# V's block sums outside the scored window: spread by DMA and weighed by GpSimd, in a fused attention and expert kernel

### What does this kernel compute?

```python
x = L0_attn_x                                   # (8, 1024, 512) f32
xn = _layernorm(x, axis=-1)
x = x + attn(xn, Wq, bq, Wk, bk, Wv, bv) + ffn(xn, w_router, w_gate, w_up, w_down)

# attn: H = 16 heads, D = 32, s = 1024
q = (x @ Wq.T + bq).reshape(b, H, s, D)         # k and v in the same way
mask = (j >= i - 128) & (j < i + 128)
scores = jnp.where(mask, qk, 0.0) * scale       # outside the mask the score is 0, not -inf
out = softmax(scores) @ v
# ffn: top-1 of 32 experts with a capacity, silu(g) * u, gate; rejected tokens add only xt
```

### Which lines change?

The sums outside the window are no longer broadcast by four products per half. One product per quarter gives them as 8 rows of 128 (one row for each query block), ScalarE copies them to `far_tiles`, the sync engine stores these 4 KB to DRAM (`outside`) and reads four rows of 128 back to all 128 partitions of `far_e`, once for each half (`far_spread`). GpSimd multiplies `far_e` with `e_out` right ahead of `normalize`; VectorE keeps only the reciprocals and the add. The block sums and their turn are done at steps 0 and 1 (before: steps 2 and 3), the new product at step 2. On the sync engine the store and the first spread stand at step 4 behind K's last moves, the second spread at step 6 behind V's store; V's fetch is put behind that spread.

```diff
     out_half_rows = out.rearrange("b s (h e) -> (b s h) e", h=2)
     xn_rows = nc.dram_tensor("xn_rows", [TOK, E], F32, kind="Internal").ap()
     v_rows = nc.dram_tensor("v_rows", [TOK, E], F32, kind="Internal").ap()
+    outside = nc.dram_tensor("outside", [2, S // P * P], F32, kind="Internal").ap()
     slot_table = nc.dram_tensor("slot_table", [SLOTS, 2], F32, kind="Internal").ap()
 
     def window(T):
...
         rden = sb1("rden", [P, 2, NT, QH])
         n_out = sb1("n_out", [P, NT, QH])
         far_rows = sb1("far_rows", [2 * NT, 2, P], F32R)
+        far_tiles = sb1("far_tiles", [NT, P])
         far_pick_r = sb1("far_pick_r", [2 * NT, NT], F32R)
         ao = sb1("ao", [P, NT, E])
         stage_v = sb1("stage_v", [P, TPQ, E])
...
         s_turned = [sem("s_turned_act"), sem("s_turned_dve")]
         s_pv, s_att = sem("s_pv"), sem("s_att")
         s_vsum, s_vsplit, s_vturn, s_frow = sem("s_vsum"), sem("s_vsplit"), sem("s_vturn"), sem("s_frow")
-        s_far, s_fare, s_dsum, s_den, s_fin, s_add, s_norm = (sem(n) for n in (
-            "s_far", "s_fare", "s_dsum", "s_den", "s_fin", "s_add", "s_norm"))
+        s_outside, s_spread = sem("s_outside"), sem("s_spread")
+        s_far, s_ftile, s_fare, s_dsum, s_den, s_fin, s_add, s_norm = (sem(n) for n in (
+            "s_far", "s_ftile", "s_fare", "s_dsum", "s_den", "s_fin", "s_add", "s_norm"))
         s_store = [sem(f"s_store{i}") for i in range(NT)]
 
         s_tabin, s_tabturn, s_token = sem("s_tabin"), sem("s_tabturn"), sem("s_token")
...
 
             def route_turn(q):
                 w.wait_ge(s_logT, q + 1)
-                if q >= 2:
-                    w.wait_ge(s_fare, 2 * (q - 2) + 2)
+                w.wait_ge(s_frow, q)
                 for t in range(TPQ):
                     m = e.transpose(p_misc[:, t * 2 * NX:(t + 1) * 2 * NX], logitT[:, t * P:(t + 1) * P],
                                     ident[0:2 * NX, 0:2 * NX])
...
             def place(q):
                 new = q % 2
                 w.wait_ge(s_route, ROUTE * q + R_HOT + TPQ - 1)
-                if q:
-                    w.wait_ge(s_frow, q)
+                w.wait_ge(s_ftile, q)
                 for t in range(TPQ):
                     terms = ([(ones_bf, seen[:, 1 - new, :])] if q else []) + \
                         [(ones_bf, onehot[:, u, :]) for u in range(t)] + [(tri, onehot[:, t, :])]
...
 
             def far_sums(q):
                 w.wait_ge(s_v[q % 2], 16 * QH * (q // 2 + 1))
-                w.wait_ge(s_route, ROUTE * min(q + 1, NQ - 1) + R_LOGIT)
-                w.wait_ge(s_add, 2 * q)
+                w.wait_ge(s_logT, min(q + 1, NQ - 1) + 1)
+                w.wait_ge(s_add, 2 * q - 1)
                 for t in range(NT):
                     for g in range(QH):
                         cols_g = slice(g * D, (g + 1) * D)
...
                                      start=jj == 0, stop=jj == nj - 1, skip_group_check=True)
                 m.then_inc(s_pv, 1)
 
-            def far_part(s):
-                q, T = divmod(s, NT)
-                h, t0 = s // 4, (T // 4) * 4
+            def far_part(q):
                 w.wait_ge(s_frow, q + 1)
                 w.wait_ge(s_pick, 1)
-                if T < 4:
-                    w.wait_ge(s_route, ROUTE * min(q + 1, NQ - 1) + R_POS + TPQ - 1)
-                else:
-                    w.wait_ge(s_logT, min(q + 2, NQ - 1) + 1)
-                    w.wait_ge(s_add, 2 * q + 1)
-                for t in range(4):
-                    m = e.matmul(p_misc[:, t * P:(t + 1) * P],
-                                 far_pick_r[:, t0 + t:t0 + t + 1].broadcast_to([2 * NT, P]), far_rows[:, q % 2, :],
-                                 start=True, stop=True)
-                m.then_inc(s_far, 1)
+                w.wait_ge(s_route, ROUTE * min(q + 1, NQ - 1) + R_LOGIT)
+                w.wait_ge(s_add, 2 * q)
+                e.matmul(p_misc[0:NT, 0:P], far_pick_r[:], far_rows[:, q % 2, :], start=True,
+                         stop=True).then_inc(s_far, 1)
 
             def finish(s):
                 q, T = divmod(s, NT)
                 h = s // 4
                 w.wait_ge(s_att, h + 1)
-                w.wait_ge(s_fare, h + 1)
                 if T >= 4:
+                    w.wait_ge(s_frow, min(q + 1, NQ - 1) + 1)
                     w.wait_ge(s_route, ROUTE * min(q + 2, NQ - 1) + R_LOGIT)
+                else:
+                    w.wait_ge(s_ftile, q + 1)
+                    w.wait_ge(s_route, ROUTE * min(q + 1, NQ - 1) + R_POS + TPQ - 1)
                 for t in range(4):
                     m = e.transpose(p_misc[:, t * P:(t + 1) * P], attT[:, t * P:(t + 1) * P], ident[:])
                 m.then_inc(s_fin, 1)
...
                 if more:
                     scores(s + 1, 0)
                     scores(s + 1, 1)
+                if T == 1 and q < NQ:
+                    far_sums_turn(q)
                 chunk(q, T, 0)
                 chunk(q, T, 1)
                 if T == 7 and q + 2 < NQ:
...
                     router_products(q + 1)
                 if T == 1 and ahead:
                     route_turn(q + 1)
-                if T == 3 and q < NQ:
-                    far_sums_turn(q)
+                if T == 2 and q < NQ:
+                    far_part(q)
                 if T == 4 and ahead:
                     place(q + 1)
                 turn_probs(s, 0)
...
                     scores(s + 1, 3)
                 turn_probs(s, 1)
                 weigh_pair(s)
-                if T == 0 and q > 0 or T == 4:
-                    far_part(s - 1)
                 if T == 1 and q > 0 or T == 5:
                     finish(s - 2)
-                if T == 2 and q < NQ:
+                if T == 0 and q < NQ:
                     far_sums(q)
                 turn_probs(s, 2)
 
...
                 w.wait_ge(s_vturn, q + 1)
                 e.activation(far_rows[:, q % 2, :], p_misc[0:2 * NT, 0:P], ACT.Copy).then_inc(s_frow, 1)
 
+            def far_tiles_out(q):
+                w.wait_ge(s_far, q + 1)
+                w.wait_ge(s_outside, 16 * q)
+                e.activation(far_tiles[:], p_misc[0:NT, 0:P], ACT.Copy).then_inc(s_ftile, 1)
+
             def exps(s, pair):
                 q, T = divmod(s, NT)
                 par = q % 2
...
             def step(s):
                 q, T = divmod(s, NT)
                 ahead, more = q + 1 < NQ, s + 1 < NS
+                if T == 1 and q < NQ:
+                    far_rows_out(q)
                 if T == 7 and q + 2 < NQ:
                     x_hi((q + 2) * TPQ)
                 if T == 2 and ahead:
...
                     stage_out(q + 1, 1, 3)
                 if T == 0 and ahead:
                     logits_out(q + 1)
-                if T == 3 and q < NQ:
-                    far_rows_out(q)
                 if T == 7 and q + 2 < NQ:
                     x_hi((q + 2) * TPQ + 1)
                 if T < 3 and ahead:
                     stage_out(q + 1, T // 2, 2 * (T % 2) + 1)
+                if T == 2 and q < NQ:
+                    far_tiles_out(q)
                 turned(s, 0)
                 if more:
                     exps(s + 1, 0)
...
                     w.wait_ge(s_pv, turn_list[n - PR][0] + 1)
                 e.tensor_copy(probT[:, n % PR, :], p_turn[:, n % 2, :]).then_inc(s_turned[1], 1)
 
-            def far_weigh(s):
+            def reciprocals(s):
                 q, T = divmod(s, NT)
                 h, par, t0 = s // 4, q % 2, (T // 4) * 4
                 four = slice(t0, t0 + 4)
-                eo = tg(e_out[:, par, four, :])
-                w.wait_ge(s_far, h + 1)
-                w.wait_ge(s_eout, s + 1)
                 w.wait_ge(s_norm, 4 * h)
-                e.tensor_tensor(cols(far_e[:]), cols(p_misc[:]), wide(eo), ALU.mult).then_inc(s_fare, 1)
                 w.wait_ge(s_dsum, 2 * h + 2)
                 e.reciprocal(tg(rden[:, par, four, :]), tg(den[:, par, four, :])).then_inc(s_den, 1)
 
...
                     masked(s + 1, 0)
                     masked(s + 1, 1)
                 if T == 1 and q > 0 or T == 5:
-                    far_weigh(s - 2)
+                    reciprocals(s - 2)
                 if T == 7 and q + 2 < NQ:
                     x_lo((q + 2) * TPQ)
                 if T == 2 and ahead:
...
                     turned(s)
                 if T == 1 and q > 0 or T == 5:
                     far_add(s - 2)
-                if T == 2 and q < NQ:
+                if T == 0 and q < NQ:
                     far_split(q)
 
             def table_out():
...
                 dst = qn[:].rearrange("p (g t) c -> p g t c", g=QH)
                 e.tensor_copy(dst[:, :, cut, :], src[:, :, cut, :]).then_inc(s_copy, 1)
 
+            def far_weigh(s):
+                q, T = divmod(s, NT)
+                h, par, t0 = s // 4, q % 2, (T // 4) * 4
+                w.wait_ge(s_spread, 16 * (h + 1))
+                w.wait_ge(s_eout, s + 1)
```

(27 more changed lines are left out.)

### What does the profiler show before the change?

How to read it: one execution, slowest core, us unless ns; L and a number is a source line. 1 busy time by engine, 2 the same in 40 slices (tenths; PEclk the granted TensorE clock), 3 DMA queues, 4 the chain that set the end, 5 groups by cost and what they waited for, 6 DMA issues and landing times.

```text
span 2285.3 us, 57844 instructions
## 1 busy us (share of the span) xinstructions
PE 2212.4 (97%) x21428; PEld 1974.3 (86%) x21428; DVE 1598.8 (70%) x4180; ACT 1487.7 (65%) x4300; POOL 1402.2 (61%) x1859
## 2 busy tenths in 40 slices
PE   5999999999999999999999999989999999999998
PEld 5888888888888888888888888878898988989897
DVE  4788778888788878888788777875555555454543
ACT  2778777777778777777787777874444444444442
POOL 5556665666666675576566566567565656565654
PEclk8999999999999999999999999999999999999999
DMA  5555655655565575566466557458565655656562
GB/s 165 122 136 125 147 140 130 146 135 131 131 154 123 132 158 132 123 146 145 126 154 135 126 132 160 116 144 234 171 199 171 190 178 187 182 178 187 170 197 47
DMA packets 341256, 342.98 MB, mean 150 GB/s; under 512 B 168725, under 2 KB 235331, under 8 KB 338928
## 3 DMA queue, kind: packets, MB, share of 16 engines
q1 hardware_dynamic: 309232, 288.97, 46.0%
q0 software_dynamic: 31744, 50.32, 11.6%
HBM read 158.77 MB, written 88.23 MB: 108 GB/s over the span
## 4 chain that ended last, share of the span: by engine, by line
PE 75%; DVE 8%; SPq 6%; issue 4%; DMA 3%; ACT 2%; POOL 1%; POOLq 0%; DVEq 0%; ACTq 0%
PE p_proj L321 11%; PE p_score L553 10%; PE p_turn L553 10%; PE p_turn L410 9%; PE p_proj L585 8%; PE p_proj L331 7%; SPq L1427 6%; PE p_score L396 5%; PE p_att L431 5%; DVE prob L963 4%; PE p_att L576 3%; DMA q_land<-stage 2%; PE p_misc L530 2%; DMA out_x<-res 2%; DVE xt L881 1%
## 5 line engine op out<-in xcount | busy, mean ns | idle before, releaser
L963 DVE CUSTOM_DVE_ANT_0 prob<-p_score,mask 128x384 f32<-128x384 f32 x768 | 577.0, 830 | 151.3 <-PE p_score L396 148.9
L684 ACT ACTIVATE prob<-prob,neg_max 128x384 f32<-128x384 f32 (+1 forms) x1024 | 595.1, 582 | 16.6
L410 PE MATMUL p_turn<-ident,prob 128*128 128x128 f32 x2816 | 430.6, 277 | 16.3 <-ACT probT L698 10.0
L321 PE MATMUL p_proj<-xt,wt 128*128 128x256 f32 x3072 | 402.4, 287 | 9.8 <-DVE xt L881 7.8
L321 PEld LDWEIGHTS p_proj<-xt,wt 128*128 128x128 f32 x3072 | 393.0, 194 | 17.2 <-issue 17.2
L410 PEld LDWEIGHTS p_turn<-ident,prob 128*128 128x128 f32 x2816 | 329.3, 141 | 47.7 <-ACT probT L698 12.5
L396 PE MATMUL p_score<-ks,qn 96*128 96x384 f32 (+1 forms) x1024 | 342.0, 390 | 19.8 <-DVE row_max L963 17.3
L698 ACT ACTIVATE probT<-p_turn 128x512 f32<-128x512 f32 x448 | 262.0, 585 | 131.7 <-PE p_turn L410 131.3
L1228 POOL CAST stage<-stage 128x256 fp32r<-128x256 f32 x256 | 103.3, 404 | 275.5 <-ACT stage L653 274.1
L1241 POOL CAST qn<-q_land 96x1024 fp32r<-96x1024 f32 x128 | 259.8, 2031 | 0.0
L396 PEld LDWEIGHTS p_score<-ks,qn 96*128 96x128 f32 x1024 | 169.3, 191 | 75.5 <-DVE row_max L963 68.5
(11 more groups left out here) (157 smaller groups left out, 4212.2 us busy)
## 6 DMA issues: line engine op xcount, KB each, us to landing
q_land<-stage SPq DMA_DIRECT2D x512, 64.0 KB, 2.1
ks<-stage SPq DMA_DIRECT2D x512, 64.0 KB
wraw_first<-in_L_ffn_w_gate SPq DMA_DIRECT2D x32, 1024.0 KB, 8.9
res<-in_L_attn_x SPq DMA_DIRECT2D x64, 256.0 KB, 3.1
out_x<-res SPq DMA_DIRECT2D x64, 256.0 KB, 2.9
xn_rows<-xn SPq DMA_DIRECT2D x64, 256.0 KB, 3.1
q_land<-q_land SPq DMA_DIRECT2D x32, 512.0 KB, 4.3
ks<-ks SPq DMA_DIRECT2D x32, 512.0 KB, 4.4
```

The source lines that it names most:

```text
L321: m = e.matmul(p_proj[:, r, 0:QT], wt[:, which, a, k, f * P:(f + 1) * P], xt[:, b, k, :], start=i == 0, stop=i == 3 * KT - 1)
L410: m = e.transpose(p_turn[:, n % 2, g * P:(g + 1) * P], prob[:, (s * QH + g) % SR, jj * P:(jj + 1) * P], ident[:])
L684: a = e.activation(prob[:, slot, 0:wd], prob[:, slot, 0:wd], ACT.Exp, bias=neg_max[:, par, T, g:g + 1], scale=SCALE, accum_out=row_sum[:, ...
L963: e.tensor_tensor_reduce(prob[:, slot, 0:CH * wd].rearrange("p (t c) -> p c t", c=CH), p_score[:, g % 2, 0:CH * wd].rearrange("p (c t) -> ...
```

### What were the times without the change?

| | |
|---|---|
| time, median of 3 | 2288.13 us (2282.76 to 2290.46) |
| the profiled execution: time, span | 2287.46 us, 2285.3 us |
| TensorE (PE) busy | 2212.4 us, 97% |
| VectorE (DVE) busy | 1598.8 us, 70% |
| ScalarE (ACT) busy | 1487.7 us, 65% |
| GpSimd (POOL) busy | 1402.2 us, 61% |
| chain that ended last | PE 75%, DVE 8%, SP queue 6%, issue 4%, DMA 3% |
| granted TensorE clock, mean | 0.99 |
| far weighing on DVE (L984), in all | 64 times, median 685 ns |
| far add on DVE (L992), in all | 64 times, median 675 ns |
| normalizing on POOL (L1272), in all | 256 times, median 398 ns; idle before it, waiting for the far add, 139.0 us |

### Did it help?

Run time went up by 8.1%.

The changed kernel takes 2472.02 us (median of 4 runs, 2469.71 to 2477.07) against 2287.03 us (4 runs, 2282.76 to 2290.46). The ratio is 1.0815, 95% interval 1.0801 to 1.0829: 185 us slower. The first far add on VectorE starts at 97.0 us before and 102.7 us after, the last at 1544.0 us and 1726.7 us. So 177 us of it lie between those two, in the attention phase, and the time behind the last add is 741 and 742 us. Over the 31.5 quarters between the two adds that is 5.6 us a quarter.

What follows compares the result with a forecast made beforehand. TensorE, busy 97% of the span, was taken to bound the attention steps. From 2288 us, minus 34 for removed products, plus 93 for TensorE's waiting, less some 12 from VectorE's shorter list: about 2335 us, between 2272 and 2385.

Steps and rivals of the forecast that it cites:

- The wait chain: Attention step 5: VectorE's far add waits behind K's moves for store, spread and weighing, until 844.8 us; VectorE stands about 4.1 us.
- the second half's weighing at step 1: Step 1: the spread has long landed, so GpSimd's weighing costs VectorE at most some tenths of a us.
- TensorE's loss: Attention steps: TensorE, partly covered by V's projection and turns, loses about 3 us a quarter, 93 us over 31.
- The credit: TensorE's list: far products go (42 us), one small product per quarter comes back (8 us); about 34 us shorter.
- The 12 us that VectorE's shorter list was to give back: Attention steps: VectorE's shorter list returns some 12 us of the total time.
- its 43 us: VectorE loses 64 operations like the 0.67 us add, 43 us, but it is not the bound.
- The other side: Steps 6 and 7: VectorE's idle time swallows the wait, TensorE loses under 0.8 us a quarter; about 2268 us; faster: 0.15.

### Why was the prediction wrong?

The forecast was 2335 us, 2272 to 2385; measured were 2472.02 us. The direction was right and the size was not: 48 us expected, 185 us measured.

**The main cause** is the place of the new transfers in the sync engine's queue, for a reader that comes soon after. The store of the sums and their spread are issued at step 4 behind K's eight moves, and VectorE's add at step 5, which works in order ahead of the masks, waits for them: 5.3 us a quarter on average, and TensorE then idles 3.9 us more a quarter than before and works at half of its clock behind the stand. With the store and the first spread put ahead of K's moves the kernel took 2342.68 us, and with the readers one step later 2323.11 us; in both VectorE's wait shrinks from 111.0 us to under 10 us between 400 and 1500 us. With the same transfers issued by ScalarE, at steps 2, 3 and 7, it took 2291.63 us, 0.2% above before, and the wait was gone. Whether ScalarE's queue or the earlier steps did that was not separated: the same steps on the sync engine's queue were not run.

**The wait chain** was read rightly in kind. The prediction took the end of K's moves, 2.1 us for the store, 2.9 us for the spread and 1.3 us for the weighing, and had VectorE stand 4.1 us. In the mean of 31 quarters of the changed kernel these were 1.6, 3.9 and 1.04 us, together 6.5 us and close to the 6.3 us forecast; that the errors of 0.5, 1.0 and 0.3 us cancelled was luck. VectorE stood 5.3 us. Most of the 1.2 us more come from the start of the chain: the prediction read one quarter of the kernel before, in which the issue of K's moves ended 5.3 us after K's last split, and the mean is 6.2 us in both kernels. So the change did not lengthen that part; the quarter was a short one. In one quarter of the changed kernel it took 7.1 us, and VectorE stood 6.00 us. That the second half's weighing at step 1 costs VectorE nothing of note held: in the kernel with the transfers on ScalarE's queue VectorE waited 0.9 us in all for GpSimd between 400 and 1500 us, which bounds both halves.

**TensorE's loss was the step that failed.** "I expect it to lose about 3 us a quarter" was too small twice. First, the longer stand: it idled 3.93 us more a quarter, 122 us in 31 quarters. Second, a term that was missing: after the stand TensorE ran at 1.2 in place of 2.4 GHz, and in one quarter 48 attention products took 2.79 us in place of 1.52. In the attention phase such stretches grew from 20 to 157 us, of which TensorE was busy 20 and 142 us; half of the difference, 61 us, is an estimate of the work lost. With 18 useless products in the stand the clock stayed up and the kernel was 51 us faster than with the stand empty. 122 and 61 us make 183 us where 93 us were forecast, close to the 185 us measured, since the credit below did not arrive. Against the kernel with the transfers on ScalarE's queue, which has the same products, the division is the same: 5.78 us a quarter more, of which 3.82 us idle and 1.96 us slower products.

**The credit** was right in size and did not arrive. The far products fell from 1.15 to 0.15 us a quarter, 32 us in 32 quarters (34 were forecast). But the kernel that issues the transfers from ScalarE, where neither VectorE nor TensorE waits for them, has a quarter of 46.34 us against 46.44 us: projections, scores and turns on TensorE take 0.98 us longer. Steps 1 to 3 changed their order, with the block sums and their turn there at other places: the two score products ahead of the turn of the sums take 0.70 us and not 0.46, and the projections at steps 1, 2 and 3 take 3.04, 2.96 and 1.65 us and not 2.96, 2.87 and 1.42; after the projection of step 6 turn and scores take 0.2 to 0.3 us more each. What sets these pitches was not isolated. The 12 us that VectorE's shorter list was to give back did not show either; VectorE was not the bound, as the prediction itself said of its 43 us.

**The other side** (the wait swallowed by VectorE's idle time in steps 6 and 7) did not occur. Of 6.00 us, 1.4 us were hidden from TensorE in that quarter, about what the prediction allowed (1.1 of 4.1).

**Not foreseen, and hidden behind the first cause:** the sync engine's queue has little room at this place. With store and first spread ahead of K's moves VectorE's wait nearly vanished (7.7 us between 400 and 1500 us), and the kernel still took 2342.68 us: the two transfers and the wait for the 4 KB between them put K's moves off by 2.1 us and the double by 2.3 us in the median, and TensorE waited 1.6 us a quarter for the double. With the reader one step later and the transfers behind K's moves the kernel took 2323.11 us. There the spread goes out 0.44 us ahead of the double, which then lands in 5.7 us and not in 4.4, and TensorE waited for it again, some 15 us of the 36 us left; what the rest is was not separated. Of these runs only the one with the transfers on ScalarE's queue, at steps 2, 3 and 7, has neither wait.

### What carries over to other kernels?

Work that is moved from a compute engine to a transfer joins a queue: add up what is issued ahead of it in that queue, its own landing, and what its reader's engine has to do next, and ask too what the issuing engine holds up while it waits for the first of two dependent transfers. Read the start of such a chain in many quarters and not in one: 5.3 us in the quarter that was read were 6.2 us in the mean. A queue on another engine, one or two steps earlier, can be worth more than the work saved: 180 us against 32 us here. When an engine that is 97% busy is made to stand for some microseconds, look at its granted clock behind the stand: here two thirds came from the stand and one third from the products after it.

### What did the runs show of the hardware?

- TensorE, after 0.39 us of work in 5 us, was granted half of its clock for the 6 us that followed, although it was busy in all of them; useless products in the stand avoided it and more than paid for themselves (2472.02 to 2420.93 us).
- A 4 KB store to DRAM took from its issue to the issue of the transfer that waits for it 1.5 us in the median of 32 quarters, up to 3.4 us in the changed kernel and up to 4.3 us in the one with the transfers ahead of K's moves; the 256 KB spread of one 2 KB row to 128 partitions landed, in the changed kernel, in 4.0 us in the median of 64 (3.0 to 7.2), where its page gives 3.2 us for loads of as many bytes with each row read once.
- A 512 KB double that was issued within half a microsecond of the 256 KB spread landed later: K's in 5.7 us in the changed kernel and 4.4 us before, Q's in 6.6 us with the transfers on ScalarE's queue and 4.3 us before. The sync engine had issued the spread in the first case, ScalarE in the second.
- GpSimd's product of 128x512 with a factor broadcast over 32 columns took 1.04 us, less than its add of two full 128x512 operands (1.28 us).
